# Two more tiles held on chip, a shorter end of a row, and additions that wait for GpSimd, in a graph layer over an 8192 x 8192 matrix

### What is the reference?

```python
h = relu(layernorm(x))                    # x: 8192 x 64, float32
X = h @ W + b                             # 64 x 64
A = adj + I                               # adj: 8192 x 8192, float32, 256 MB
d = rsqrt(A.sum(axis=1))                  # needs a whole row of A
z = (d[:, None] * A * d[None, :]) @ X
z = (z - z.mean(0)) * rsqrt(z.var(0) + 1e-5) * gamma + beta
return x + leaky_relu(z, 0.01)
```

### What was edited?

The pool has 25 slots instead of 24, and 21 tiles may be held instead of 19. Room for it comes from a smaller accumulator (two rows of 512 instead of four, and `rs` apart), from constants put into the scratch tile, and from `zsave` and `stats`, which move into a slot reserved from row 13 on. A row's first tile is folded at once into `racc`; every later half tile is added into the same `racc`. The closing tile's first half is summed by TensorE straight from the tile, into the same PSUM columns as the degree, and VectorE adds the second half alone. In rows 4 to 10 VectorE's first addition waits until GpSimd has scaled the rows of the degree just found. The layer norm's transposes and products get a PSUM bank each, the exchange of halves uses two slices of the identity, and the planner's constants follow.

```diff
-SLOTS = 24
-HELD = 19
+SLOTS = 25
+HELD = 21
+LATE_ROW = 13
+CALM_ROWS = range(4, 11)
-EVAC_AT = (8, 6)
+LN_BANKS = (5, 6)
+EVAC_AT = (LATE_ROW, 3)
...
+        if (step["g"], step["t"]) == (LATE_ROW, 0) and step["kind"] != "again":
+            reserve()
+        if step["kind"] in ("again", "xt") and len(reserved) == 1:
+            reserve()
+            reserve()
...
-        racc = sb("racc", [P, RB, TS])
-        zsave = sb("zsave", [P, TS])
+        racc, rs = sb("racc", [P, 2, TS]), sb("rs", [P, TS])
+        late = pool_t[:, reserved[0][0]]
+        zsave, stats = late[:, 0], late[:, 1, 0:12 * G + 3]
...
                 for k in range(RB):
+                    if k == 2 and ld["split"] is not None:
+                        wait_rest(pe, ld)
...
-            def degree(g):
-                pe.wait_ge(summed, row_sum[g])
+            def half_sum(g):
+                ld = closing_load[g]
+                wait_load(pe, ld)
                 if g >= 1:
                     pe.wait_ge(deg_ready, g)
-                for k in range(RB):
-                    mm = nc.tensor.matmul(dps[:, k:k + 1], rs[:, P * k:P * (k + 1)], ones[:, 0:1], start=True, stop=True)
+                for k in range(RB // 2):
+                    for r in range(RB):
+                        nc.tensor.matmul(dps[:, r:r + 1], tile(ld)[:, k, P * r:P * (r + 1)], ones[:, 0:1],
+                                         start=k == 0 and r == 0, stop=False)
+
+            def degree(g):
+                pe.wait_ge(summed, closing_load[g]["summed"])
+                for r in range(RB):
+                    mm = nc.tensor.matmul(dps[:, r:r + 1], rs[:, P * r:P * (r + 1)], ones[:, 0:1],
+                                          start=False, stop=r == RB - 1)
                 mm.then_inc(deg_mm, 1)
...
-                    if step["block"] >= 2 and not step["closes_row"]:
+                    if step["block"] == 1:
+                        if g in CALM_ROWS:
+                            dve.wait_ge(y_ready, g)
+                        if sums:
+                            dve.wait_ge(summed, sums)
+                        nc.vector.tensor_tensor(racc[:], tile(ld)[:, 0:2], tile(ld)[:, 2:4], ALU.add).then_inc(summed, 1)
+                        sums += 1
+                    elif not step["closes_row"]:
                         for a in range(2):
-                            part = racc[:, 2 * a:2 * a + 2]
-                            other = tile(step["with"]) if step["block"] == 2 else racc
-                            if sums >= 2:
-                                dve.wait_ge(summed, sums - 1)
-                            if step["block"] == 2 and a == 1 and g >= 1:
-                                dve.wait_ge(deg_mm, g)
-                            nc.vector.tensor_tensor(part, tile(ld)[:, 2 * a:2 * a + 2], other[:, 2 * a:2 * a + 2],
+                            dve.wait_ge(summed, sums)
+                            nc.vector.tensor_tensor(racc[:], racc[:], tile(ld)[:, 2 * a:2 * a + 2],
                                                     ALU.add).then_inc(summed, 1)
                             sums += 1
-                        if step["folds"]:
+                    if step["folds"]:
+                        dve.wait_ge(summed, sums)
+                        if g >= 1:
+                            dve.wait_ge(deg_mm, g)
+                        link(nc.vector.tensor_tensor(rs[:], racc[:, 0], racc[:, 1], ALU.add))
+                    if step["closes_row"]:
+                        wait_rest(dve, ld)
+                        for k in range(2, RB):
                             dve.wait_ge(summed, sums)
-                            link(nc.vector.tensor_tensor(racc[:, 0:2], racc[:, 0:2], racc[:, 2:4], ALU.add))
-                            link(nc.vector.tensor_tensor(rs, racc[:, 0], racc[:, 1], ALU.add))
-                    if step["closes_row"]:
-                        for k in range(RB):
-                            if k == 2:
-                                wait_rest(dve, ld)
-                            if k >= 1:
-                                dve.wait_ge(summed, sums)
-                            nc.vector.tensor_tensor(rs, rs, tile(ld)[:, k], ALU.add).then_inc(summed, 1)
+                            nc.vector.tensor_tensor(rs[:], rs[:], tile(ld)[:, k], ALU.add).then_inc(summed, 1)
                             sums += 1
```

More of the change, by code:

```diff
@@ L100, in make_steps @@
                 step["block"] = nth
[L101 to L112, removed]
+                adds += 1 if nth == 1 else 2
+                step["load"]["summed"] = adds
+                if nth == blocks:
                     step["load"]["split"] = g
@@ L128, in make_steps @@
             step["deg"] = G - 1
+    steps[-1]["load"]["split"] = G
     return steps
-LOAD, TURN, ADD, CLOSE, FOLD, PIECE = 2.49, 2.6, 2.42, 2.95, 2.0, 2.1
-PRODUCT, COLD, DEGREE, SCALE = 1.97, 3.5, 1.6, 2.6
+LOAD, TURN, FIRST, ADD, CLOSE, FOLD, PIECE = 2.49, 2.6, 1.25, 2.5, 1.5, 0.75, 2.1
+PRODUCT, COLD, PART, DEGREE, SCALE = 1.97, 3.6, 2.9, 1.5, 2.8
 def make_plan(steps):
@@ L143, in make_plan @@
     occupant = {}
-    waiting, y_at, begun = [], {}, set()
+    waiting, y_at, begun, parts_done = [], {}, set(), set()
     now = dict(pe=0.0, dve=15.0, act=15.0, load=6.0)
@@ L163, in pe_step @@
         start, u = max(best[0], now["pe"]), best[2]
+        length = COLD if start > now["pe"] + 4.0 else PRODUCT
         for d in waiting:
-            if d["kind"] == "deg" and d["ready"]() < start + PRODUCT:
-                start, u = max(start, d["ready"]()), d
+            if d["kind"] != "product" and u["kind"] == "product":
+                r = d["ready"]()
+                if r is not None and r < start + length:
+                    start, u = max(start, r), d
         waiting.remove(u)
         pe_order.append(u)
-        if u["kind"] == "deg":
+        if u["kind"] == "part":
+            now["pe"] = start + PART
+            parts_done.add(u["g"])
+        elif u["kind"] == "deg":
             now["pe"] = start + DEGREE
@@ L196, in make_plan, with reserve @@
     reserved = []
+    def reserve():
+        s = min(free_at, key=lambda q: (free_at[q], q))
+        reserved.append((s, occupant.get(s)))
+        del free_at[s]
     for step in steps:
         ld = step["load"]
[L199 to L203, removed]
+        if (step["g"], step["t"]) == (LATE_ROW, 0) and step["kind"] != "again":
[3 more added lines that the diff above has]
+            reserve()
         while min(free_at.values()) > now["load"] - 2 * LOAD and pe_step(min(free_at.values())):
@@ L224, in make_plan @@
         elif step["kind"] == "tile":
-            if step["block"] > 1:
-                while step["g"] >= 1 and step["g"] - 1 not in y_at:
+            if step["block"] == 1 and step["g"] >= 1 and far_pieces(step["g"] - 1):
+                while step["g"] - 1 not in y_at:
                     assert pe_step(float("inf"))
[L228 to L234, removed]
+                if step["g"] in CALM_ROWS:
+                    now["dve"] = max(now["dve"], y_at[step["g"] - 1])
+            took = CLOSE if step["closes_row"] else FIRST if step["block"] == 1 else ADD
+            now["dve"] = max(now["dve"], ld["land"]) + took
+            ld["sum_end"] = now["dve"]
             enqueue_product(ld, False)
-            if step.get("folds"):
+            if step["folds"]:
                 now["dve"] += FOLD
             if step["closes_row"]:
-                at = now["dve"]
-                u = dict(kind="deg", g=step["g"], seq=-1, ready=lambda at=at: at)
-                waiting.append(u)
+                g, at = step["g"], now["dve"]
+                half_landed = ld["land"] - LOAD / 2
+                waiting.append(dict(kind="part", g=g, seq=-2, ready=lambda at=half_landed: at))
+                waiting.append(dict(kind="deg", g=g, seq=-1, ready=lambda g=g, at=at: at if g in parts_done else None))
         elif step["kind"] == "again":
@@ L309, in layer_kernel @@
     steps = make_steps()
-    products, pe_order, z_slots = make_plan(steps)
+    products, pe_order, reserved = make_plan(steps)
+    z_slots = reserved[1:]
     chains, finals, pe_program = make_chains(products, pe_order)
@@ L313, in layer_kernel @@
     xt_loads = [ld for ld in loads if ld["kind"] == "xt"]
-    row_sum = {s["g"]: s["load"]["summed"] for s in steps if s["closes_row"]}
+    closing_load = {s["g"]: s["load"] for s in steps if s["closes_row"]}
     row_end = {s["g"]: s["n"] for s in steps if s["closes_row"]}
@@ L329, in layer_kernel @@
         y = sb("y", [P, NB, F])
-        racc = sb("racc", [P, RB, TS])
-        zsave = sb("zsave", [P, TS])
[L332 to L336, removed]
+        racc, rs = sb("racc", [P, 2, TS]), sb("rs", [P, TS])
+        cst = sb("cst", [P, P + F + 2])
+        ident, ones = cst[:, 0:P], cst[:, P:P + F]
+        gam, bet = cst[:, P + F:P + F + 1], cst[:, P + F + 1:P + F + 2]
+        deg = sb("deg", [P, 2, RB])
```

(72 more changed lines are left out.)

19 lines of the change are left out of this document (8 added, 11 removed).

### What does the profiler show before the change?

One profiled execution on the slowest core, in us unless ns is written; L12 is line 12 of the kernel. 1 busy time (PEld: TensorE's weight loads), 2 busy tenths in 40 slices (PEclk: granted clock), 3 DMA queues, 4 the chain that ended last, 5 costly groups with the idle time before them and its releaser, 6 DMA issues.

```text
span 824.8 us, 11127 instructions
## 1 busy us (share of the span) xinstructions
PE 569.0 (69%) x4548; PEld 409.5 (50%) x4548; DVE 523.5 (63%) x576; ACT 142.9 (17%) x189; POOL 64.4 (8%) x62
## 2 busy tenths in 40 slices
PE   0434435526374758595767877989898989998883
PEld 0323224324253637373646564758585856655541
DVE  2594585354566879787989899999999911001113
ACT  3712853443322020202010000000000000000002
POOL 0221010000000000000010101010101021111100
PEclk9999657859595959696969797989898989999997
DMA  9999999999999999999999899999999999999993
GB/s 369 422 420 419 393 422 395 421 420 421 417 421 421 419 412 414 414 416 422 416 414 420 366 413 419 417 423 419 421 419 420 419 420 420 421 421 421 420 416 140
DMA packets 50882, 336.54 MB, mean 408 GB/s; under 512 B 5520, under 2 KB 5520, under 8 KB 15120
## 3 DMA queue, kind: packets, MB, share of 16 engines
q1 hardware_dynamic: 50688, 335.57, 98.5%
q10 hardware_dynamic: 144, 0.26, 0.1%
HBM read 333.71 MB, written 2.10 MB: 407 GB/s over the span
## 4 chain that ended last, share of the span: by engine, by line
DMA 32%; issue 28%; PE 27%; DVE 8%; POOL 3%; ACT 1%; SPq 0%; DVEq 0%; ACTq 0%; POOLq 0%
DMA tiles<-adjt_dram 31%; PE acc L509 24%; DVE racc L644 2%; POOL rstd L458 2%; PE dps L519 1%; DMA cst<-consts_dram 1%; DVE racc L657 1%; POOL dinv L462 1%; PE acc L542 1%; DVE mean L676 1%; DVE var L685 1%; PE dps L527 1%; PE acc L506 1%; DVE tiles L678 1%; POOL y L466 0%
## 5 line engine op out<-in xcount | busy, mean ns | idle before, releaser
L509 PE MATMUL acc<-tiles,y 128*64 128x256 f32 x4096 | 501.4, 405 | 69.8 <-DMA tiles<-adjt_dram 50.7
L509 PEld LDWEIGHTS acc<-tiles,y 128*64 128x64 f32 x4096 | 346.5, 146 | 203.2 <-DMA tiles<-adjt_dram 65.0
L644 DVE TENSOR_TENSOR racc<-tiles,racc 128x1024 f32<-128x1024 f32 x300 | 353.8, 1228 | 36.6 <-DMA tiles<-adjt_dram 25.8
L601 ACT ACTIVATE tiles<-tiles 128x2048 f32<-128x2048 f32 (+3 forms) x72 | 113.0, 1572 | 230.0 <-DMA tiles<-adj_dram 230.0
L519 PE MATMUL dps<-cst,racc 128*128 128x1 f32 x128 | 28.1, 341 | 113.4 <-DVE racc L657 113.4
L519 PEld LDWEIGHTS dps<-cst,racc 128*128 128x128 f32 x128 | 26.8, 309 | 122.6 <-DVE racc L657 120.3
L705 DVE TENSOR_TENSOR tiles<-acc,racc 128x256 f32<-128x256 f32 x16 | 6.7, 416 | 113.4 <-PE acc L509 113.4
L644 DVE TENSOR_TENSOR racc<-tiles 128x1024 f32<-128x1024 f32 x32 | 38.5, 1235 | 54.2 <-DMA tiles<-adjt_dram 50.5
L462 POOL TENSOR_TENSOR dinv<-deg,power 128x4 f32<-128x4 f32 x16 | 21.3, 1329 | 547.0 <-DVE deg L666 357.5
L657 DVE TENSOR_TENSOR racc<-racc,tiles 128x512 f32<-128x512 f32 x64 | 44.3, 692 | 3.3
L607 ACT ACTIVATE deg<-dps,cst 128x4 f32<-128x4 f32 x5 | 1.3, 264 | 244.1 <-PE dps L519 244.1
(11 more groups left out here) (40 smaller groups left out, 148.6 us busy)
## 6 DMA issues: line engine op xcount, KB each, us to landing
tiles<-adjt_dram SPq DMA_DIRECT2D x240, 1024.0 KB, 18.3
tiles<-adj_dram SPq DMA_DIRECT2D x43, 1024.0 KB, 16.0
tiles<-adjt_dram SPq DMA_DIRECT2D x32, 512.0 KB, 15.2
tiles<-adj_dram SPq DMA_DIRECT2D x20, 768.0 KB, 17.3
tiles<-xn_dram SPq DMA_DIRECT2D x1, 2048.0 KB, 8.7
tiles<-xt_dram SPq DMA_DIRECT2D x2, 1024.0 KB, 26.5
out_dram<-tiles SPq DMA_DIRECT2D x4, 256.0 KB, 2.5
out_dram<-tiles SPq DMA_DIRECT2D x2, 512.0 KB, 2.7
```

The costliest lines, as they stand in the source:

```text
L509: mm = nc.tensor.matmul(row[F * h:F * (h + 1), :], y[:, RB * u["c"] + k, :], tile(ld)[:, k, HALF * h:HALF * (h + 1)], start=opens and k == ...
L601: last = nc.scalar.activation(piece(ld)[:, r], piece(ld)[:, r], ACT.Copy, accum_out=farpart[:, g % 2, k + r, at:at + 1])
L644: nc.vector.tensor_tensor(part, tile(ld)[:, 2 * a:2 * a + 2], other[:, 2 * a:2 * a + 2], ALU.add).then_inc(summed, 1)
```

### What were the times without the change?

| | |
|---|---|
| median of 3 runs | 825.08 us (824.78 to 827.05) |
| the profiled execution, its own time | 826.88 us |
| its span in the trace | 824.8 us |
| busy: TensorE (PE) | 569.0 us, 69% |
| busy: VectorE (DVE) | 523.5 us, 63% |
| busy: ScalarE (ACT) | 142.9 us, 17% |
| busy: GpSimd (POOL) | 64.4 us, 8% |
| moved by DMA | 336.54 MB, 408 GB/s in the mean |

### Did it help?

Run time stayed within half a per cent, down by 0.45%.

The changed kernel takes 821.68 us (median of 8 runs, 820.33 to 825.41) against 825.71 us for the kernel before: a ratio of 0.9955, with a 95% interval of 0.9935 to 0.9974. That is 4.0 us faster; 9.1 us had been forecast (825.1 to 816). The profiled execution's span fell from 824.8 to 818.6 us.

What follows compares the result with a forecast made beforehand. The prediction took the kernel to be bound by its tile loads (queue busy 98.5% of the span, 2.5 us a block): 825.1 - 10.0 for four fewer loads + 1 for additions and new gaps gives 816 us, range 811 to 823.

Steps and rivals of the forecast that it cites:

- longer additions and new holes in the loads: Additions on one accumulator, some hundredths of a microsecond longer each, and new gaps in the loads: 1 us lost together.
- Four loads fewer, 10.0 us: Upper blocks: 66 kept with 21 held tiles instead of 62 with 19; four loads of 2.5 us fall away.
- The shorter end of a row about pays for the slot: Row ends: one free slot fewer costs one load's time; less folding and adding on VectorE saves 2.7 us.
- the gate: Row ends: free slots must cover the way from a row's last sum to its scaled features; no separate size.
- VectorE's wait in rows 4 to 10: Rows 4 to 10: waiting lets GpSimd's power run nearer its quiet 1.0 us than its mean of 1.33 us.
- The rival named in the forecast: Four free slots don't cover a row's end; six more row ends lose 17 us: 832 us; chance of slower 0.09.

### Why the forecast had the direction and not the size

The forecast was 816 us: 10.0 us saved by four fewer loads, 1 us lost to longer additions and new holes in the loads. The kernel came out at 821.7 us, from 825.7.

- **Four loads fewer, 10.0 us: right.** The far pieces fell from 58 to 54 blocks and the tile queue's bytes from 335.57 to 331.37 MB, which is 10.0 us at 420 GB/s.
- **The main cause of the smaller gain: with two more tiles held in only one more slot, four slots instead of five are free at a row's end, and the load queue runs dry there.** The idle time of the loads rose from 8.8 to 14.0 us, 5.2 us where 1 us had been put for them and longer additions; 10.0 - 5.2 = 4.8 us stands beside a measured 4.0. With 20 tiles held instead of 21, the changed kernel had five free slots again, lost 7.5 us, and took 819.6 us although it loads two blocks more. The kernel before with 20 held instead of 19, thus with four free, lost 19.7 us and took 831.1 us although it loads two blocks fewer. At the end of row 11 the mechanism can be read off: in both kernels the loads resume 8.6 us after the row's closing tile has landed, with five loads queued behind it before (12.4 us of work) and four now (9.9 us), and a load issued into a nearly dry queue takes 4.8 us to land.
- **"The shorter end of a row about pays for the slot": the step that failed.** The forecast set one load's time (2.5 us) against 2.7 us saved by VectorE. The 2.7 us were there (2.1 us for fold and closing additions instead of 4.9). But they reach the loads only in a part of the rows. With the old row end the slot cost 10.4 us (831.1 - 825.7, and two loads' 5.0); with four slots free, the new row end made good 4.2 us of it in rows 4 to 8 (6.8 us of idle loads became 2.6) and lost another 1.7 us in rows 10 to 12 (6.3 became 8.0). With the new row end the slot still cost about 7 us (821.7 - 819.6, and 5.0; the first difference is within the noise, so 5 to 9 us; by the idle time of the loads, 14.0 - 7.5, it is 6.5).
- **What the forecast took for the gate isn't the gate everywhere.** It measured the way from a row's last sum to its scaled features. At the end of row 11 those were ready 8.0 us after the closing tile had landed, where it had been 10.2, yet the loads resumed 8.6 us after it as before. The slot that comes free first there is that of the next row's first tile, and that needs no new features. Before, it was freed by VectorE's addition, which waited for the degree (505.65 us; TensorE's product was done at 503.30). Now VectorE's addition is early, and the slot is freed by TensorE's product, which begins at 502.42 us, behind the half sum (TensorE's sum of the closing tile's first half, 3.58 us there) and the degree, where it began at 499.62 us. Which of the two, the order or the work, weighs more in rows 10 to 12 stays open: with the product put ahead of the degree at rows 11 and 12, one hole closed and the other grew. With VectorE closing the row in place of the half sum the kernel took 828.1 us, 6.4 us more, but there too the degree came first, and the product began later still.
- **The additions on one accumulator cost more than was put on them.** The forecast called them some hundredths of a microsecond longer, saw VectorE at about the pace of the loads in the last rows, and put 1 us on that and on new holes together. An addition takes 1.29 us in place of 1.23, so a tile costs VectorE 2.57 us and a load 2.5: in long rows VectorE falls behind, and closes the row later after its closing tile. With 20 tiles held in the changed kernel, five slots free, VectorE began to close rows 10 and 11 only 2.7 and 2.5 us after their closing tile had landed, and the holes there remained (2.6 and 2.0 us); at row 12 it began 0.2 us after it, and the hole was 0.3 us. That VectorE's lateness causes these holes is argued from this; no run changed the additions alone.
- **VectorE's wait in rows 4 to 10: the forecast's gain from it wasn't there.** It argued from GpSimd's mean of 1.33 us for the power against 1.01 us undisturbed. In the kernel before the slow ones (1.82 to 1.96 us) were those of rows 1 and 10 to 14; those of rows 3 to 9, which the wait covers, took 1.01 us already (and the scaling behind it 0.61 us, but for 1.36 at row 9). In the changed kernel without the wait, two of them (rows 7 and 9) took 1.96 us, so it does protect GpSimd there, but that kernel took 820.1 us, no slower than with it.
- **The rival named in the forecast had the right mechanism.** It said that four free slots would not cover a row's end, and put 17 us on it, for 832 us. With the old row end a slot fewer cost 10.4 us, not 17; that this kernel took 831.1 us, nearly the rival's time, is luck, for it saves two loads and not four. In the changed kernel, with the new row end, the slot cost about 7 us.

### What carries over to other kernels?

In a pool that a load queue feeds, the number of free slots when the most tiles are held is a latency budget: free slots times the load's time must cover the longest wait for the next release and the restart of the queue, and what is missing is paid at every such point. At the end of row 11 four loads last 9.9 us, the wait was 8.6 us, and the loads still ran dry, because a load issued late takes 4.8 us to land in place of 2.5. So count what an additional held tile saves once against what a missing slot costs at each stage's end, here 2.5 us a load against about 7 to 10 us a slot. And find which release restarts the queue before shortening a path: a faster result helps only the loads that wait for it. An engine that sums what the queue brings must also keep ahead of it: 2.57 us a tile against 2.5 us a load adds up over a row.

### What did the runs show of the hardware?

- GpSimd's power of four elements per partition took 1.01 us alone and up to 2.09 us beside VectorE's additions of two SBUF operands (1.23 us each). The Trainium skill, on the page SBUF — State Buffer, section "SBUF: two separate sides", says that such a VectorE operation and a GpSimd one that reads SBUF take turns on a shared pair of ports, each for a whole instruction; the trace agrees: at row 9's end, with VectorE's wait for GpSimd taken out, an addition ran from 419.84 to 421.07 us, and the power that began at 419.97 us took 1.96 us, 0.95 us more, which is less than one addition.
- TensorE's clock is low at the end of row 11, just where the loads wait for it. In the changed kernel TensorE has nothing to do for 6.37 us before the closing tile of row 11 lands; the granted clock is 1.00 from 480 to 494 us and 0.51 from 494 to 508, that is near 1.2 of 2.4 GHz:

```profile
480.00:494.00 14.00, 10.07 (x94) 8.63 (x90) 13.00 (x12) 0.00 (x0) 0.00 (x0) 1.00 1.01 422
494.00:508.00 14.00, 10.96 (x52) 8.46 (x54) 12.64 (x12) 0.26 (x1) 2.66 (x2) 0.51 0.92 369
```

The half sum took 3.58 us there; at row 14, in a stretch with a granted clock of 1.00, it took 1.95 us. The kernel before idles there too (9.09 us, a granted clock of 0.67 from 494 to 508 us), so the low clock isn't new. But the changed kernel puts the half sum into that stretch, where it takes 1.6 us more than at row 14. TensorE wasn't kept busy in any run to see what the clock would give back.
